# An edge sum whose VectorE comparisons take one operand from PSUM, with its edge layer on two halves of the array

**Profile.** The page is one execution under the profiler, slowest core; times in us unless marked ns, Lnnn a source line. Parts: engine busy times, 40 slices in busy tenths (PEclk is TensorE's granted clock), DMA queues, the critical chain, the costliest instruction groups (busy, mean ns, idle before and its releaser), DMA issues. The chain is left out here.

```text
span 7405.1 us, 103639 instructions
## 1 busy us (share of the span) xinstructions
PE 6172.4 (83%) x25807; PEld 4069.6 (55%) x25807; DVE 4866.8 (66%) x9619; ACT 2268.0 (31%) x4792; POOL 3787.9 (51%) x3259
## 2 busy tenths in 40 slices
PE   0888888888888878888888689999999999996665
PEld 0666666656666644444444356666666666664222
DVE  6888888878788854444444577777878777872222
ACT  1222222222222222222222024444444444441111
POOL 2777777787877740000000057777777777760000
PEclk9988889898888989999999799999999999998777
DMA  4777777777777750000000366565656555651001
GB/s 166 238 235 234 234 235 236 238 225 236 222 237 240 235 167 5 4 5 4 5 4 5 108 189 184 173 181 171 185 173 185 172 176 169 186 165 60 29 29 32
DMA packets 529230, 1106.26 MB, mean 149 GB/s; under 512 B 127124, under 2 KB 296600, under 8 KB 528600
## 3 DMA queue, kind: packets, MB, share of 16 engines
q0 software_dynamic: 207360, 637.22, 29.3%
q1 hardware_dynamic: 267784, 352.32, 15.0%
q10 hardware_dynamic: 53712, 112.61, 4.8%
HBM read 942.78 MB, written 159.03 MB: 149 GB/s over the span
## 5 line engine op out<-in xcount | busy, mean ns | idle before, releaser
L1474 POOL DMA_INDIRECT sum_rows<-feat_in,sum_index x1620 | 1762.1, 1088 | 2190.5 <-DMA sum_index<-in_src 1635.1
L530 POOL DMA_INDIRECT sum_terms<-x_plus_b,sum_index x1620 | 1996.6, 1232 | 525.7 <-issue 454.3
L565 PE MATMUL sum_ps<-sum_terms,sum_hot 128*128 128x512 f32 x3240 | 1085.1, 460 | 320.1 <-DMA sum_terms<-x_plus_b,sum_index 225.5
L1501 PE MATMUL sum_ps_out<-sum_part,sum_near 128*128 128x512 f32 (+1 forms) x2808 | 1267.4, 575 | 50.2 <-ACT sum_part L1582 36.7
L552 PE MATMUL sum_ps_h<-sum_w,sum_attr 65*128 65x256 f32 x3248 | 932.4, 413 | 106.6 <-DVE sum_earlier_b L688 106.6
L632 ACT ACTIVATE sum_terms<-sum_ps_h 128x512 fp32r<-128x512 f32 x812 | 485.6, 598 | 1696.0 <-PE sum_ps_h L552 1695.9
L1624 DVE SCALAR_TENSOR_TENSOR sum_rows<-sum_rows,sum_iw,sum_high 128x256 fp32r<-128x256 f32 x1620 | 671.4, 480 | 462.5 <-ACT sum_high L1574 461.6
L1574 ACT ACTIVATE sum_high<-sum_rows,sum_iw 128x256 fp32r<-128x256 f32 x1620 | 681.9, 496 | 889.9 <-DMA sum_rows<-feat_in,sum_index 846.1
L565 PEld LDWEIGHTS sum_ps<-sum_terms,sum_hot 128*128 128x128 f32 x3240 | 626.0, 207 | 557.7 <-issue 227.6
L694 DVE SCALAR_TENSOR_TENSOR sum_terms<-sum_ps_h,sum_terms 128x512 fp32r<-128x512 f32 x812 | 557.1, 686 | 458.0 <-ACT sum_terms L632 445.8
L1491 PEld LDWEIGHTS sum_ps_part<-sum_right,sum_left 128*128 128x128 f32 x5292 | 681.4, 194 | 259.0 <-issue 149.2
(11 more groups left out here) (213 smaller groups left out, 6704.6 us busy)
## 6 DMA issues: line engine op xcount, KB each, us to landing
hot<-sum_hot SPq DMA_DIRECT2D x162, 640.0 KB, 5.9
sum_hot<-hot ACTq DMA_DIRECT2D x324, 320.0 KB
sum_near<-feat_out SPq DMA_DIRECT2D x702, 128.0 KB, 2.7
sum_attr<-in_edge_attr SPq DMA_DIRECT2D x162, 320.0 KB, 5.3
sum_terms<-x_plus_b,sum_index POOLq DMA_INDIRECT x1620, 4.1
sum_rows<-feat_in,sum_index POOLq DMA_INDIRECT x1620
acc<-in_x SPq DMA_DIRECT2D x1, 6272.0 KB, 27.3
x_plus_b<-prep_high SPq DMA_DIRECT2D x7, 896.0 KB, 4.4
```

Source lines behind the costliest of these rows:

```text
L530: pool.indirect_dma_start(out=terms[:, r, j, 0, :, :].rearrange("p h c -> p (h c)"), out_offset=None, in_=dram["x_plus_b2"], in_offset=bas ...
L565: mm = nc.tensor.matmul(ps[:, k].rearrange("p g c -> p (g c)"), hot[:, (u // RING) % 2, 2 * (u % RING) + j, :], terms[:, r, j, :, half, :] ...
L1474: pool.indirect_dma_start(out=rows[:, r, j, :], out_offset=None, in_=dram["feat_in"], in_offset=bass.IndirectOffsetOnAxis(ap=index[:, g // ...
L1501: mm = nc.tensor.matmul(ps_out[:, k, 0:size, :].rearrange("p j n -> p (j n)"), near[:, c % WIN, k * P:(k + 1) * P], part[:, c % 2, 0:size, ...
```

**Old kernel.**

| what | value |
|---|---|
| time, median of 3 (lowest to highest) | 7418.75 us (7386.36 to 7422.24) |
| the profiled execution's own time | 7406.84 us |
| span of its trace | 7405.1 us |
| busy over the span: PE, weight loads, DVE, ACT, POOL | 83%, 55%, 66%, 31%, 51% |
| gathers of this edge sum: 1620 | 1996.6 us busy, 1232 ns each |
| field products (L740), 1000 to 2000 us | 129, 187.3 us busy |
| slots (L737), 1000 to 2000 us | 129, 104.9 us busy |
| one-hots (L703), 1000 to 2000 us | 64, 94.8 us busy |
| bucket one-hots (L709), 1000 to 2000 us | 22, 37.7 us busy |
| low parts (L694), 1000 to 2000 us | 321, 220.1 us busy |
| edge layer (L552), four matmul records of a pair, at 1511.11 us | 1.03 us |
| four summing matmuls (L565) of a pair, at 1510.08 us | 1.20 us |

**Task.**

```python
e = jax.nn.relu(ea @ ee_w1 + ee_b1) @ ee_w2 + ee_b2
msg = x[src] + e
agg = jax.ops.segment_sum(msg, dst, num_segments=n)
h = (1.0 + eps) * x + agg
...
a_in = jax.ops.segment_sum(feat_in[src] * iw[:, None], dst, num_segments=N)
a_out = jax.ops.segment_sum(feat_out[dst] * ow[:, None], src, num_segments=N)
```

**Modification.** One-hots of ten tiles, bucket one-hots, slots and field products are element-wise VectorE operations with two SBUF inputs. Their small input (target numbers, the chunk's sort values, ranks) is now first copied into a PSUM bank `ps_put` (the ranks are reduced into it) and read from there, repeated along the free axis. To have a bank for it, the chunk sums `ps` go from two banks to one, so that a chunk's first sum waits for the window copy of the chunk before, which is moved a step ahead; the moved window shares the bank of the ranks, and its matmuls and adds come later in the chunk. The hidden layer's PSUM goes from three to two buffers, each of two banks. Its attributes no longer carry a row of ones: the two tiles of a pair lie on partitions 0 to 63 and 64 to 127, each is multiplied on its half of the array, and the bias is added by a bfloat16 matmul over a split of the bias in three parts. Those parts are made once, ahead of the loop.

```diff
-        attr = n.sb("attr", [EC + 1, 2, THIRD, P])
-        w1 = n.sb("w1", [EC + 1, C])
+        attr = n.sb("attr", [2 * EC, 2, RING, P])
+        w1 = n.sb("w1", [2 * EC, C])
...
-        ps_h = n.ps("ps_h", [P, 3, 2, C])
-        ps = n.ps("ps", [P, 2, 2, C])
-        ps_m = n.ps("ps_m", [P, 2 * C])
+        ps_h = n.ps("ps_h", [P, 2, 2, 512])
+        ps = n.ps("ps", [P, 2 * C])
+        ps_put = n.ps("ps_put", [P, 512])
+        put_sort = ps_put[:, 0:SORT_W]
+        put_near = ps_put[:, SORT_W:SORT_W + 2 * THIRD].rearrange("p (k t) -> p k t", k=2)
+        put_rank = ps_put[:, SORT_W + 2 * THIRD:SORT_W + 2 * THIRD + CT]
         ps_rank = n.ps("ps_rank", [P, 512])
+        ps_m = ps_rank
...
-                if isinstance(n_pair, int):
-                    if n_pair >= 3:
-                        pe.wait_ge(low_ready, n_pair - 2)
-                else:
-                    pe.wait_ge(low_ready, n_pair - 2)
-                for j in range(2):
-                    mm = nc.tensor.matmul(ps_h[:, u % 3, j, :], attr[:, k, 2 * at + j, :], w1[:],
-                                          start=j == 0, stop=j == 1, skip_group_check=True)
+                if not isinstance(n_pair, int) or n_pair >= 2:
+                    pe.wait_ge(low_ready, n_pair - 1)
+
+                sides = (slice(0, EC), slice(EC, 2 * EC))
+                for j, rows in enumerate(sides):
+                    nc.tensor.matmul(ps_h[:, u % 2, j, 0:C], ones_b[rows, :], b1_rows[rows, :], start=True, stop=False)
+                for j, rows in enumerate(sides):
+                    mm = nc.tensor.matmul(ps_h[:, u % 2, j, 0:C], attr[rows, k, at, :], w1[rows, :], start=False,
+                                          stop=True)
                 mm.then_inc(hidden_ps, 1)
...
+                if v == 0 and (not first or k):
+                    pe.wait_ge(window_copied, i * 2 + k)
...
-                    if v == 2 and (not first or k):
-                        copy_window(c - 1, 1 - k)
+                    if v == 1 and (not first or k):
+                        copy_window(c - 1)
...
+                v.tensor_copy(put_near[:, q % 2], near[:, bass.ds(third * THIRD, THIRD)]).then_inc(near_put, 1)
+                v.wait_ge(near_put, third + 1)
                 v.tensor_tensor(hot[:, q % 2], iota[:].unsqueeze(1).to_broadcast([P, THIRD, P]),
-                                near[:, bass.ds(third * THIRD, THIRD)].unsqueeze(2).to_broadcast([P, THIRD, P]),
+                                put_near[:, q % 2].unsqueeze(2).to_broadcast([P, THIRD, P]),
                                 ALU.is_equal).then_inc(hot_ready, 1)
...
+                v.tensor_copy(put_sort, sort[:]).then_inc(sort_put, 1)
+                v.wait_ge(sort_put, c + 1)
                 v.tensor_tensor(oh[:], t["iota_buckets"][:].unsqueeze(2).to_broadcast([P, BUCKETS, CT]),
-                                sort[:, 0:CT].unsqueeze(1).to_broadcast([P, BUCKETS, CT]), ALU.is_equal
+                                put_sort[:, 0:CT].unsqueeze(1).to_broadcast([P, BUCKETS, CT]), ALU.is_equal
                                 ).then_inc(oh_ready, 1)
...
-                with nc.allow_low_precision("ranks below 128 are exact"):
-                    v.tensor_reduce(rank[:, bass.ds(c * CT, CT)], place[:].rearrange("p s t -> p t s"), AX, ALU.add).then_inc(rank_ready, 1)
+                v.tensor_reduce(put_rank, place[:].rearrange("p s t -> p t s"), AX, ALU.add).then_inc(rank_ready, 1)
...
+                    v.tensor_copy(rank[:, bass.ds(c * CT, CT)], put_rank)
...
-                                rank[:, bass.ds(c * CT + unit * UNIT, UNIT)].unsqueeze(2).to_broadcast([P, UNIT, P]),
+                                put_rank[:, tiles].unsqueeze(2).to_broadcast([P, UNIT, P]),
...
-                                sort[:, CT:].rearrange("p (t f) -> p t f", f=FIELDS)[:, tiles, :].unsqueeze(3)
+                                put_sort[:, CT:].rearrange("p (t f) -> p t f", f=FIELDS)[:, tiles, :].unsqueeze(3)
                                 .to_broadcast([P, UNIT, FIELDS, BUCKETS]), ALU.mult).then_inc(unit_ready, 1)
```

More of the change, by code:

```diff
@@ L408, in sum_edges @@
         index = n.sb("index", [P, 2, THIRD], I32)
-        attr = n.sb("attr", [EC + 1, 2, THIRD, P])
-        w1 = n.sb("w1", [EC + 1, C])
+        attr = n.sb("attr", [2 * EC, 2, RING, P])
+        w1 = n.sb("w1", [2 * EC, C])
+        b1 = n.sb("b1", [P, C])
+        b1_part = n.sb("b1_part", [P, 3, C], BF16)
+        b1_rest = n.sb("b1_rest", [P, 2, C])
+        b1_row = n.sb("b1_row", [P, 3])
+        b1_rows = n.sb("b1_rows", [P, C], BF16)
         hot = n.sb("hot", [P, 2, THIRD, P], F32R)
@@ L429, in sum_edges @@
         moved = n.sb("moved", [P, 2, P])
-        ps_h = n.ps("ps_h", [P, 3, 2, C])
-        ps = n.ps("ps", [P, 2, 2, C])
-        ps_m = n.ps("ps_m", [P, 2 * C])
+        ps_h = n.ps("ps_h", [P, 2, 2, 512])
[4 more added lines that the diff above has]
+        put_rank = ps_put[:, SORT_W + 2 * THIRD:SORT_W + 2 * THIRD + CT]
         ps_rank = n.ps("ps_rank", [P, 512])
+        ps_m = ps_rank
         ps_rec = n.ps("ps_rec", [P, 512])
-        consts = n.sem("consts")
+        consts, b1_loaded, b1_steps = n.sem("consts"), n.sem("b1_loaded"), n.sem("b1_steps")
         index_loaded = [n.sem(f"index_loaded{u}") for u in range(2)]
@@ L440, in sum_edges @@
         hot_stored = [n.sem(f"hot_stored{u}") for u in range(2)]
+        sort_put, near_put = n.sem("sort_put"), n.sem("near_put")
         sort_loaded, records_stored = n.sem("sort_loaded"), n.sem("records_stored")
@@ L461, in _, with load_attr @@
         def _(sp):
-            sp.dma_start(w1[0:EC, :], a["ee_w1"]).then_inc(consts, 16)
-            sp.dma_start(w1[EC:EC + 1, :], a["ee_b1"].unsqueeze(0)).then_inc(consts, 16)
+            sp.dma_start(b1[:], row(a["ee_b1"])).then_inc(b1_loaded, 16)
+            for j in range(2):
+                sp.dma_start(w1[j * EC:(j + 1) * EC, :], a["ee_w1"]).then_inc(consts, 16)
+            def load_attr(k, tile, pairs):
+                rows = a["edge_attr"][:, bass.ds(tile * P, 2 * pairs * P)].rearrange("e (u j p) -> j e u p", j=2, p=P)
+                for j in range(2):
+                    sp.dma_start(attr[j * EC:(j + 1) * EC, k, 0:pairs, :], rows[j]).then_inc(attr_loaded[k], 16)
             def load_sort(c):
@@ L487, in body @@
                     tile = (i * 6 + q) * THIRD
-                    sp.dma_start(attr[0:EC, k].rearrange("e t p -> e (t p)"),
-                                 a["edge_attr"][:, bass.ds(tile * P, THIRD * P)]).then_inc(attr_loaded[k], 16)
+                    load_attr(k, tile, RING)
                     sp.dma_start(index[:, k, :], a["src"][:, bass.ds(tile, THIRD)]).then_inc(index_loaded[k], 16)
@@ L503, in _ @@
             sp.wait_ge(summed, (bodies * 6 - 1) * RING)
-            sp.dma_start(attr[0:EC, 0, 0:4, :].rearrange("e t p -> e (t p)"),
-                         a["edge_attr"][:, TILES * P:(TILES + 4) * P]).then_inc(attr_loaded[0], 16)
+            load_attr(0, TILES, 2)
             store_hots(bodies * 6 - 1, 1)
@@ L544, in edge_network, with sum_pair @@
                 if at == 0:
-                    pe.wait_ge(attr_loaded[k], (i * 3 + u // (2 * RING)) * 16 + 16)
-                if isinstance(n_pair, int):
-                    if n_pair >= 3:
-                        pe.wait_ge(low_ready, n_pair - 2)
-                else:
-                    pe.wait_ge(low_ready, n_pair - 2)
-                for j in range(2):
-                    mm = nc.tensor.matmul(ps_h[:, u % 3, j, :], attr[:, k, 2 * at + j, :], w1[:],
-                                          start=j == 0, stop=j == 1, skip_group_check=True)
+                    pe.wait_ge(attr_loaded[k], (i * 3 + u // (2 * RING)) * 32 + 32)
+                if not isinstance(n_pair, int) or n_pair >= 2:
[6 more added lines that the diff above has]
+                                          stop=True)
                 mm.then_inc(hidden_ps, 1)
-            def sum_pair(i, u):
+            def sum_pair(i, u, first):
                 r, k, v = u % RING, u // PAIRS, u % PAIRS
@@ L562, in sum_pair @@
                 pe.wait_ge(low_ready, n_pair + 1)
+                if v == 0 and (not first or k):
+                    pe.wait_ge(window_copied, i * 2 + k)
                 for j in range(2):
                     for half in range(2):
-                        mm = nc.tensor.matmul(ps[:, k].rearrange("p g c -> p (g c)"),
+                        mm = nc.tensor.matmul(ps[:],
                                               hot[:, (u // RING) % 2, 2 * (u % RING) + j, :],
@@ L574, in sum_ranks @@
                 pe.wait_ge(rank_read, c * 3 + piece + 1)
+                if piece == 0 and (not isinstance(c, int) or c >= 2):
+                    pe.wait_ge(moved_added, c * 2 - 1)
                 lo, hi = RANK_PIECES[piece]
@@ L590, in sum_unit, with move_window @@
                 mm.then_inc(unit_summed, 1)
-            def move_window(c, side):
+            def move_window(c, side, last=False):
```

(41 more changed lines are left out.)

**Predicted.** GpSimd's gathers set the edge sum's 46.9 us a chunk; afterwards VectorE was expected to set about 42 us, 4.8 us less, times 54 chunks: 260 us saved. Forecast 7160 us, 8 times in 10 between 7050 and 7300 us.

**Outcome.** New time over old: 0.9709, so faster.

The changed kernel takes 7184.18 us (median of 4, 7177.84 to 7190.58) against 7406.88 us of the kernel before on the same chip: a ratio of 0.9709, 95% interval 0.9688 to 0.9731, so about 223 us or 2.9% faster.

A forecast was written before the change was run, and what follows sets the result against it.

The forecast's parts named there:

- GpSimd sets the pace, and TensorE is not far behind it: Edge sum before: gathers issue one behind the other, 46.9 us a chunk; TensorE is busy about 39.3 us a chunk.
- The rival: Edge sum: TensorE, 84% busy before, sets the pace and its shorter edge layer made the gain; no chance given.
- The running sum keeps its hold, at most 2.5 us a chunk, so the gathers need about 39.5 us: Edge sum: the running sum keeps two SBUF inputs and holds a gather; GpSimd alone needs 30 x 1.25 + 2 us.
- Of 7.4 us a chunk VectorE lets 4.8 through, setting about 42 us: Edge sum: GpSimd could save up to 7.4 us a chunk, but VectorE, busy about 37.4 us, limits it to 4.8 us.
- The halves overlap and take 0.4 us off a pair's 1.03 us: Edge layer on TensorE: two halves, if they overlap, take about 0.4 of 1.03 us a pair, 6 us a chunk.
- Copies and the single bank's wait give some of it back: Each chunk: small copies into PSUM add about 1 us on VectorE; TensorE's window-copy wait gives nearly 1 us back.
- The way to the other side: Slower case: bias matmuls add 3 to 4 us to TensorE, stalls pass 47 us a chunk: about 7480 us; slower 0.05.

**Why the prediction was right.**

Forecast were 7160 us, between 7050 and 7300, and it came to 7184.18 us. The main cause of the gain: before, VectorE's one-hots, bucket one-hots, slots and field products had two SBUF inputs, and a GpSimd gather that met one was held until some 0.8 us after its end. As gathers set the pace of the edge sum, that was its time. With one input read from PSUM they hold no gather: the mean gather, from 1000 to 2000 us, fell from 1247 to 1025 ns and a chunk of 30 gathers from 46.6 to 42.6 us. Shown by one edit: the changed kernel with that one tile back in SBUF took 7387.42 us, with gathers at 1261 ns and a chunk of 46.6 us. TensorE's granted clock rose too, but at the same 0.97 GpSimd got through 130 instructions in 200 us with the tile in SBUF and 139 with it in PSUM, so the clock is not the cause.

What the traces show of holding is nearly all or nothing: a gather takes 0.95 us, or it ends 0.75 us (running sum) to 0.83 us after a two-input operation that had begun before it. Of the 800 gathers before that took more than 0.96 us, 782 end so, and 15 more the same time after a second one that followed right behind the first. The Trainium skill (SBUF — State Buffer, "Who interferes with whom") says that a VectorE instruction with two SBUF inputs contends with a GpSimd instruction that reads SBUF, and one with at most one SBUF input, outside the two-port modes, does not; the traces agree, with 2.04 us beside the one-hots with two inputs and 0.95 us beside the same one-hots with one. The same section reports a probe in which `tensor_tensor` did not stall a DMA; for these gathers, which read their indices from SBUF, the measurement decides: they are stalled. That it is the read of the indices that waits is not shown.

Point by point:

- *GpSimd sets the pace, and TensorE is not far behind it.* Right. With the edge layer as before and only the operands in PSUM, the kernel took 7206.22 us: 232 us of gain over the kernel with both parts undone (7438.27 us). The rival, a gain by TensorE's shorter edge layer, is worth 51 us alone (7438.27 to 7387.42 us) and 22 us behind the freed gathers (7206.22 to 7184.18 us), which is not clear of the noise: the ratios to the kernel before are 0.9725 and 0.9709, with intervals that overlap.
- *The running sum keeps its hold, at most 2.5 us a chunk, so the gathers need about 39.5 us.* The size was right: after, the mean of 1025 ns is 80 ns above a bare gather's 945; times 704 gathers, over 23 running sums, that is 2.4 us each, and 37.5 + 2.4 = 39.9 us.
- *Of 7.4 us a chunk VectorE lets 4.8 through, setting about 42 us.* The number was near (4.0 us less, 42.6 us), the step was not, so the nearness is in part luck: VectorE does not set the pace alone. Cutting its reduction of the ranks by 2.55 us a chunk gave 7178.18 us, cutting its slot comparison by some 3.2 us gave 7173.77 us, 0.3 us a chunk each; freeing the gathers from the running sum as well, by reading its second input from PSUM, gave 7180.27 us, 0.5 us a chunk. Only the slot cut and the freed running sum together gave 7099.58 us, 2.0 us a chunk. The gathers at 39.9 us and VectorE at 38.4 us busy (180.08 of 200 us, times 42.6) are two limits of nearly one size. That they take turns through the ring of five pairs, each adding its waits to the other, is a reading of the waits and not shown by itself. Where the rest went shows in GpSimd's own waits, which the forecast has no term for. Over the edge sum its gathers got 330.1 us shorter, but its idle time before them grew by 117.5 us: 75.0 us more ended by a load of indices, 52.9 us more by a pair's sum, less 10.5 us of the rest. The kernel issues a load of indices only when the ten tiles that had its buffer are summed, and it lands 5.1 us later (median, 1000 to 2000 us), so a late sum can stand behind both; whether an earlier load would gain was not tried.
- *The halves overlap and take 0.4 us off a pair's 1.03 us.* They overlap, but bias and both halves together span 0.72 us, 0.3 us less. The Trainium skill (TensorEngine Tiling (Array Packing), "Key Properties") says that different tiles of the array can execute matmuls in parallel; the trace agrees: the four float32 records of a pair, with a mean of 387 ns, lie within 0.60 us, where on the whole array, in the changed kernel with the edge layer as before, four of 394 ns lie within 1.03 us.
- *Copies and the single bank's wait give some of it back.* Right and small: with both parts undone, what is left of the change cost 24 us.
- *The way to the other side*, halves that do not overlap and stalls at the single bank beyond 47 us a chunk, did not come about; even with the whole-array edge layer on the new banks the chunk was 43.0 us.

**What to carry to other kernels.**

Where GpSimd issues gathers one behind the other, and they set the pace, compare their mean with their median (1232 and 950 ns here, before): if the long ones end a fixed time after an element-wise VectorE operation with two SBUF inputs, move the smaller input to PSUM, even at the price of a copy and of a bank taken from another buffer. VectorE's own durations show nothing of this; it is seen only in the engine beside it. And when the first limit falls, the next may be two at once: an engine at 90% busy whose work can be cut without gain is not proof that another sets the pace, until both are cut together; and a limit that is freed shows up in part as waits elsewhere, here for indices and sums.

**What the runs showed of the hardware that was not expected.**

What decides is which of the two began first: a gather that is under way is not held by an operation that begins a little after it. In the kernel with the tile back in SBUF, the timeline has

```profile
1519.20 0.81 DVE L774 TENSOR_TENSOR sum_slot<-sum_iota_b,sum_ps_put 128x640 bf16<-128x640 bf16 x1
...
1519.81 1.02 POOL L544 DMA_INDIRECT sum_terms<-x_plus_b,sum_index  x1 [0.30 <-issue]
1519.93 1.45 DVE L777 TENSOR_TENSOR sum_fields<-sum_oh_t,sum_ps_put 128x1250 bf16<-128x1250 bf16 x1
```

The field product, with two SBUF inputs, began 0.12 us after the gather and did not hold it. The gather's 1.02 us are the end of the slot comparison, which had begun before it: it ends 0.82 us after that, as a held gather does. A gather that began 0.48 us after the start of a field product took 1.79 us. In this trace and the one before together, all 18 gathers that began 0.04 to 0.1 us after the start of such an operation were held until its end, while none of 318 that nothing held when one began was held by it. Of 513 that were held already when the next one began, 491 were released at the end of the first, 22 only at the end of the second. So the number of holds depends on how the two engines' steps fall, and not only on how much two-input work there is.
